# A delta layer whose inverse is built by doubling: X turned from its own transpose, and half a tile in the last level

## The chip, the cores and the metric

The kernel runs on one core of a Trainium2 chip. The metric is the device time of one execution in microseconds; the median of three runs stands for a kernel. One execution was recorded by the hardware profiler, and all rows below are of that one.

## The reference

Two layers run over 16 x 256 tokens of width 128. The first has a Mamba-like branch with an FFT branch beside a mixture of experts; the second, L1, has a delta-rule attention beside a feed-forward part with 4-bit rounding. Only the delta rule matters here:

```python
def step(S, inp):
    q_t, k_t, v_t, b_t = inp
    kS = jnp.einsum('bhk,bhkv->bhv', k_t, S)
    delta = (v_t - kS) * b_t[..., None]
    S = S + jnp.einsum('bhk,bhv->bhkv', k_t, delta)
    o_t = jnp.einsum('bhk,bhkv->bhv', q_t, S)
    return (S, o_t)
```

with 4 heads of 32 channels, normalised q and k, and S starting from zero in each sequence of 256 tokens.

## The kernel before

The kernel does not step through tokens. `layer1` (L1342) cuts each sequence into two chunks of 128 tokens. Inside a chunk all deltas at once are the solution of a triangular system, so the kernel needs the inverse of a unit lower triangular 128 x 128 matrix per chunk and head. It builds it by doubling: level l takes the inverses of the diagonal blocks of 2^(l+1) rows and fills in the off-diagonal blocks of twice the size. M holds the strictly triangular products of keys, X the inverse so far, XT its transpose; both start from the identity plus the first off-diagonal entries (L1787 to L1788). The constant NL is 6, so there are levels 0 to 5, after which XT is complete; it alone is used then (L1502).

A turn (i) of the loop handles two sequences (s = 0 and 1, the groups of the text) with four heads each; there are eight turns. A turn has 16 slots: two blocks (ck = 0, 1: the first and second chunk) of eight. Slot k = 0 of a block makes the products of keys (`bd`, `fm`) and PT, slots k = 1 to 6 are levels l = k - 1, slot k = 7 computes the deltas D, the outputs o and the state S. In a level of the kernel before

- TensorE makes, for each group, four products of M and XT (one per head) in PSUM bank A[s] (L1480);
- ScalarE copies half of the columns, those of the odd blocks, into QT (L1643 to L1644);
- TensorE makes, except in the last level, four products of QT and X in bank A[s] (L1486), which are the new entries of X, and in all levels four products of X and QT in bank C[s] (L1488), which are the new entries of XT;
- VectorE copies them under a mask into X (L1799, not in the last level) and XT (L1800) by `grow` (L1775).

In the rows `a_bank<-a_XT,a_M` is the first kind of product, `a_bank<-a_X,a_QT` the second, for X, and `a_bank<-a_QT,a_X` the third, for XT. Almost all matmuls have the helper's line L1453, all copies of ScalarE L1628, all masked copies L1778. A matmul of f32 shows as two records (x8 is four heads), a transpose as one.

The order on each engine is that of the code: in each slot first `main` (the delta layer), then `tail` (output, residual and layer norm of the turn before), `feed` (the rounded feed-forward part of this turn) and `head` (projection, convolution and normalisation of the next turn). The table AT (L1360) says in which slot each step of these stands, XQ and HQ (L1365) how many steps of the 4-bit rounding VectorE does in a slot. An engine works its queue strictly in this order and waits at semaphores: VectorE for `xx_ready`, TensorE for `x_ready` and `q_out`, ScalarE for `q_ready`. The lines of the rounding are L1852 to L1875, of the convolution L1910 and L1912, of the scaling of the keys L1925 to L1931, of the addition to the output L1901. Each engine's program for the middle six turns is a loop; the first turn has no tail, the last no head of a next one.

Of the kernel before, what the change touches and what calls it, by code (L numbers as in the profile page):

```python
# [14 lines left out]
P = 128  # L15
# [30 lines left out]
AH, AD = 4, 32  # L46
# [1295 lines left out]
def layer1(nc, xn2_dram, xn2T_dram, x1_dram, out_dram, consts):  # L1342
# [12 lines left out]
    NPAIR, ROW, G = B // 2, 2 * L, 4  # L1355
    NL = NLEV - 1
    SLOTS = 2 * (NL + 2)

# [7 lines left out]
    with ExitStack() as ctx:  # L1366
# [42 lines left out]
        A, C = (0, 2), (1, 3)  # L1409
        at = lambda i, ck, s: (i * 2 + ck) * 2 + s  # L1410

        with nc.Block() as block:
# [35 lines left out]
            def _(pe):  # L1448
# [6 lines left out]
                def main(i, slot):  # L1455
# [17 lines left out]
                    elif k <= NL:  # L1473
                        l = k - 1
                        for s in range(2):
                            wait("x_ready", at(i, ck, 0) * (NL + 1) + 2 * l + s + 1)
                            if l == 0:
                                wait("m_out", at(i, ck, s) + 1)
                            for hd in range(AH):
                                ins = mm(bank[:, A[s], hd * P:(hd + 1) * P], M[:, s, hd, :], XT[:, s, hd, :])  # L1480
                            ins.then_inc(s_["q_ready"], 1)
                        for s in range(2):
                            wait("q_out", at(i, ck, 0) * NL + 2 * l + s + 1)
                            if l < NL - 1:
                                for hd in range(AH):
                                    mm(bank[:, A[s], hd * P:(hd + 1) * P], QT[:, s, hd, :], X[:, s, hd, :])  # L1486
                            for hd in range(AH):
                                ins = mm(bank[:, C[s], hd * P:(hd + 1) * P], X[:, s, hd, :], QT[:, s, hd, :])  # L1488
                            ins.then_inc(s_["xx_ready"], 1)
# [133 lines left out]
            def _(act):  # L1623
# [11 lines left out]
                def main(i, slot):  # L1635
# [5 lines left out]
                    elif k <= NL:  # L1641
                        for s in range(2):
                            wait("q_ready", at(i, ck, 0) * NL + 2 * (k - 1) + s + 1)  # L1643
                            copy(cols_h(QT[:, s], 1 << k, 1), cols_h(h4(A[s]), 1 << k, 1)).then_inc(s_["q_out"], 1)  # L1644
                    else:
# [114 lines left out]
            def _(dve):  # L1760
# [19 lines left out]
                def main(i, slot):  # L1780
# [12 lines left out]
                    elif k <= NL:  # L1793
                        l = k - 1
                        for s in range(2):
                            wait("xx_ready", at(i, ck, 0) * NL + 2 * l + s + 1)
                            dve.sem_inc(s_["level_begun"], 1)
                            if l < NL - 1:
                                grow(0, k, X[:, s], cols_h(h4(A[s]), 1 << k, 0))  # L1799
                            grow(1, k, XT[:, s], cols_h(h4(C[s]), 1 << k, 1)).then_inc(s_["x_ready"], 1)  # L1800
                    else:
# [270 lines left out]
```

## Time and profile before

| | us |
|---|---|
| median of three runs | 2739.73 |
| lowest and highest run | 2730.44 to 2741.24 |
| the profiled execution | 2741.3 |
| its span, first to last instruction | 2739.5 |
| TensorE matmuls busy in the span | 2195.1 |
| TensorE weight loads busy (beside matmuls) | 1359.7 |
| VectorE busy | 1952.3 |
| ScalarE busy | 1196.5 |
| GpSimd busy | 907.9 |
| granted TensorE clock, mean of the span | 0.887 |

The busy times are sums over stages that are limited by different things; GpSimd's, for one, lies wholly ahead of the delta layer, whose eight turns fill the last third of the span. So the rows are taken from that stage: windows for the load of the engines, and instructions in order of time for who waits for whom. The clock is given as a share of 2.4 GHz, so 0.50 is 1.2 GHz. A record of a matmul includes the time in which it runs out of the array beside its successor, so the pace of a series is read between the starts of two series.

### The profile page before, as it was taken

The numbers are of one execution on the slowest core, as the hardware profiler recorded it, in microseconds if no ns is written. First come the engines' busy times: TensorE is split into PE (matmuls) and PEld (weight loads), VectorE is DVE, ScalarE is ACT, GpSimd is POOL, SyncE is SP. The second block draws the span as 40 slices with busy tenths as digits, with TensorE's granted clock in tenths as the row PEclk, the third lists the DMA queues.
The fourth block names the chain that finished last, engine by engine and source line by source line (L and its number), as shares of the span: only waits on it lengthen the run. The fifth ranks groups of instructions, "written<-read, shape, count | busy, mean of one in ns | idle before, by whom it ended". The sixth has DMA issues, their size and how long they took to land. (4 is left out here: it accounts for less than half of the span.)

```text
span 2739.5 us, 28065 instructions
## 1 busy us (share of the span) xinstructions
PE 2195.1 (80%) x9417; PEld 1359.7 (50%) x9417; DVE 1952.3 (71%) x2098; ACT 1196.5 (44%) x2026; POOL 907.9 (33%) x549
## 2 busy tenths in 40 slices
PE   3603869899898989989899881278989999899987
PEld 2303624333343433334343330167778887778876
DVE  5710157988889798898979884767768676686765
ACT  1002455646555664655555541434333434333332
POOL 0063035766566575656657670000000000000000
PEclk7856989999899999999999995588989999899998
DMA  7002332333233332323323325300000000000000
GB/s 262 0 22 71 99 116 108 123 118 124 102 139 102 117 120 101 139 102 139 102 108 129 106 82 137 100 1 12 20 1 19 0 19 19 0 19 0 15 12 5
DMA packets 110231, 206.21 MB, mean 75 GB/s; under 512 B 10488, under 2 KB 87475, under 8 KB 93152
## 3 DMA queue, kind: packets, MB, share of 16 engines
q1 hardware_dynamic: 104288, 195.90, 20.2%
q0 software_dynamic: 5888, 9.61, 1.8%
q8 instruction: 31, 0.51, 0.1%
q14 instruction: 24, 0.20, 0.0%
HBM read 181.72 MB, written 27.26 MB: 76 GB/s over the span
## 5 line engine op out<-in xcount | busy, mean ns | idle before, releaser
L400 POOL TENSOR_TENSOR m_h<-m_h,m_crow 128x1024 f32<-128x1024 f32 x256 | 596.4, 2352 | 430.4 <-DVE m_h L707 251.5
L714 DVE TENSOR_TENSOR_SCAN m_h<-m_dA,m_h 128x1024 f32<-128x1024 f32 x256 | 571.9, 2275 | 162.4 <-ACT m_dA L498 159.1
L644 PE MATMUL m_psY<-m_h,mc_ident 128*128 128x512 f32 x768 | 364.7, 612 | 34.3 <-DVE m_h L720 29.9
L498 ACT ACTIVATE m_dA<-m_delta,m_negA 128x510 f32<-128x510 f32 x512 | 325.0, 677 | 107.6 <-DVE m_h L714 106.8
L707 DVE TENSOR_TENSOR m_h<-m_brow,m_dx 128x2048 f32<-128x2048 f32 x128 | 336.8, 2631 | 5.2 <-PE m_psY L644 4.8
L613 PE MATMUL m_psF<-m_G,mc_wf 128*128 128x512 f32 x640 | 300.6, 617 | 16.1 <-ACT m_Z L509 16.1
L644 PEld LDWEIGHTS m_psY<-m_h,mc_ident 128*128 128x128 f32 x768 | 147.8, 194 | 226.7 <-issue 181.2
L1453 PE MATMUL a_bank<-a_XT,a_M 128*128 128x128 f32 x1536 | 208.2, 289 | 46.9 <-DVE a_XT L1778 46.3
L1453 PEld LDWEIGHTS a_bank<-a_XT,a_M 128*128 128x128 f32 x1536 | 193.5, 202 | 66.4 <-DVE a_XT L1778 49.3
L1628 ACT ACTIVATE a_QT<-a_bank 128x256 f32<-128x256 f32 x192 | 74.6, 389 | 347.3 <-PE a_bank L1453 347.3
L613 PEld LDWEIGHTS m_psF<-m_G,mc_wf 128*128 128x128 f32 x640 | 122.4, 196 | 192.7 <-issue 163.3
L1453 PE MATMUL a_bank<-a_QT,a_X 128*128 128x128 f32 x1536 | 201.5, 276 | 0.0
L1453 PEld LDWEIGHTS a_bank<-a_QT,a_X 128*128 128x128 f32 x1536 | 187.6, 194 | 0.0
L1453 PE MATMUL a_bank<-a_X,a_QT 128*128 128x128 f32 x1280 | 175.1, 281 | 0.0
L1453 PEld LDWEIGHTS a_bank<-a_X,a_QT 128*128 128x128 f32 x1280 | 161.8, 198 | 0.0
L1778 DVE COPY_PREDICATED a_X<-lc_levels,a_bank 128x256 f32<-128x256 int32 x160 | 79.5, 497 | 105.7 <-PE a_bank L1453 99.1
L600 PE MATMUL m_psG<-m_xnp,mc_wk 128*128 128x512 f32 x256 | 129.9, 654 | 23.5 <-ACT m_u L461 13.1
L1778 DVE COPY_PREDICATED a_XT<-lc_levels,a_bank 128x256 f32<-128x256 int32 x224 | 118.6, 529 | 19.4 <-PE a_bank L1453 19.4
L613 PE MATMUL m_psF<-mc_dft,m_Z 128*128 128x512 f32 x256 | 116.6, 598 | 1.0 <-ACT m_Z L513 1.0
L613 PE MATMUL m_psF<-mc_dft,m_U 128*128 128x512 f32 x256 | 116.4, 598 | 0.0
L600 PE MATMUL m_psG<-m_u,mc_xp 128*64 128x512 f32 (+1 forms) x128 | 74.1, 710 | 52.7 <-ACT m_dt L463 52.0
L933 POOL DMA_INDIRECT slots_scratch<-r_xbuf,r_ibuf x64 | 63.1, 986 | 136.0 <-issue 133.3
(314 smaller groups left out, 3247.0 us busy)
## 6 DMA issues: line engine op xcount, KB each, us to landing
m_brow<-bc_scratch SPq DMA_DIRECT2D x64, 1024.0 KB, 4.9
m_crow<-bc_scratch SPq DMA_DIRECT2D x64, 1024.0 KB, 4.6
cr_convw<-in_convw SPq DMA_DIRECT2D x1, 5120.0 KB, 22.8
e_w<-in_w SPq DMA_DIRECT2D x16, 256.0 KB, 2.9
slots_scratch<-r_zeros SPq DMA_DIRECT2D x1, 2560.0 KB, 9.4
e_xs<-slots_scratch SPq DMA_DIRECT2D x8, 320.0 KB, 4.9
rows_scratch<-e_ys POOLq DMA_DIRECT2D x8, 320.0 KB, 4.6
xrows<-in_x SPq DMA_DIRECT2D x4, 512.0 KB, 5.1
```

Of the source, the lines that this page charges most:

```text
L400: pool.tensor_tensor(hs, hs, crow[:, g % 2, 2 * k:2 * k + 2, :], ALU.mult).then_inc(hc_done, 1)
L498: ins = act.activation(dA[:, e % 2, n, :, 1:], dr, ACT.Exp, scale=negA[:, r, k:k + 1])
L600: mm = pe.matmul(out, lhsT=lhsT, rhs=rhs, start=start, stop=stop)
L613: mm = pe.matmul(psF[:], lhsT=lhsT, rhs=rhs, start=n == 0, stop=n == len(mms) - 1)
L644: mm = pe.matmul(psY[:, c, :], lhsT=ident[:], rhs=turned(h[:, un % NB, n, :]), start=False, stop=un >= 14 and n == last - 1)
L707: dve.tensor_tensor(h[:, un % NB], brow[:, g % 2], dx[:, r, c, :].unsqueeze(1).broadcast_to([P, 4, ROW]), ALU.mult).then_inc(dbu_done, 1)
L714: dve.tensor_tensor_scan(hq, dA[:, k].rearrange("p n s l -> p (n s l)"), hq, 0.0, ALU.mult, ALU.add).then_inc(scan_done, 1)
L933: pool.indirect_dma_start(slots_dram, bass.IndirectOffsetOnAxis(ap=ibuf[:, b, k, n:n + 1], axis=0), xbuf[:, b, n, :], None, bounds_check=N ...
L1453: return pe.matmul(out, lhsT=lhsT, rhs=rhs, start=start, stop=stop, **kw)
L1628: return act.activation(out, in_, ACT.Copy)
L1778: return dve.copy_predicated(cols_h(T, 1 << k, t), mask.bitcast(I32), source)
```

## The change

In levels 1 to 5 TensorE transposes XT of the group, as it is at the start of the level, into bank C[s], four transposes right behind the products of M and XT; ScalarE copies from there the columns of X that the level before has changed, behind its copy into QT. The products of QT and X, bank A's second use, are gone, and so are VectorE's masked copies into X. Level 0 uses X as it was set up, so it has no transposes. In the last level the two remaining products take 64 of the columns of M and X as weights and stream 64 columns of XT and QT, into 64 partitions of the banks; ScalarE copies 64 partitions into QT, and VectorE writes the quarter of XT by a plain copy. The semaphores `q_ready` and `q_out` count 2 steps in level 0 and 4 in the others; `copies` gives the count.

```diff
-    NL = NLEV - 1
+    NL, H = NLEV - 1, P // 2
...
+        def copies(l, s, turned):
+
+            return s + 1 if l == 0 else 2 + 4 * (l - 1) + 2 * s + 1 + turned
...
                             for hd in range(AH):
-                                ins = mm(bank[:, A[s], hd * P:(hd + 1) * P], M[:, s, hd, :], XT[:, s, hd, :])
+                                if l < NL - 1:
+                                    ins = mm(bank[:, A[s], hd * P:(hd + 1) * P], M[:, s, hd, :], XT[:, s, hd, :])
+                                else:
+                                    ins = mm(bank[0:H, A[s], hd * P + H:(hd + 1) * P], M[:, s, hd, 0:H], XT[:, s, hd, H:P])
                             ins.then_inc(s_["q_ready"], 1)
+                            if l > 0:
+                                for hd in range(AH):
+                                    ins = pe.transpose(bank[:, C[s], hd * P:(hd + 1) * P], XT[:, s, hd, :], ident[:])
+                                ins.then_inc(s_["q_ready"], 1)
                         for s in range(2):
-                            wait("q_out", at(i, ck, 0) * NL + 2 * l + s + 1)
-                            if l < NL - 1:
-                                for hd in range(AH):
-                                    mm(bank[:, A[s], hd * P:(hd + 1) * P], QT[:, s, hd, :], X[:, s, hd, :])
+                            wait("q_out", at(i, ck, 0) * (2 * NL - 1) + copies(l, s, l > 0))
                             for hd in range(AH):
-                                ins = mm(bank[:, C[s], hd * P:(hd + 1) * P], X[:, s, hd, :], QT[:, s, hd, :])
+                                if l < NL - 1:
+                                    ins = mm(bank[:, C[s], hd * P:(hd + 1) * P], X[:, s, hd, :], QT[:, s, hd, :])
+                                else:
+                                    ins = mm(bank[0:H, C[s], hd * P + H:(hd + 1) * P], X[:, s, hd, 0:H], QT[:, s, hd, H:P])
                             ins.then_inc(s_["xx_ready"], 1)
...
                         for s in range(2):
-                            wait("q_ready", at(i, ck, 0) * NL + 2 * (k - 1) + s + 1)
-                            copy(cols_h(QT[:, s], 1 << k, 1), cols_h(h4(A[s]), 1 << k, 1)).then_inc(s_["q_out"], 1)
+                            wait("q_ready", at(i, ck, 0) * (2 * NL - 1) + copies(k - 1, s, False))
+                            rows = slice(0, P if k < NL else H)
+                            copy(cols_h(QT[rows, s], 1 << k, 1), cols_h(h4(A[s])[rows], 1 << k, 1)).then_inc(s_["q_out"], 1)
+                            if k > 1:
+                                wait("q_ready", at(i, ck, 0) * (2 * NL - 1) + copies(k - 1, s, True))
+                                copy(cols_h(X[:, s], 1 << (k - 1), 0), cols_h(h4(C[s]), 1 << (k - 1), 0)).then_inc(s_["q_out"], 1)
...
-                            if l < NL - 1:
-                                grow(0, k, X[:, s], cols_h(h4(A[s]), 1 << k, 0))
-                            grow(1, k, XT[:, s], cols_h(h4(C[s]), 1 << k, 1)).then_inc(s_["x_ready"], 1)
+                            if k < NL:
+                                grow(1, k, XT[:, s], cols_h(h4(C[s]), 1 << k, 1)).then_inc(s_["x_ready"], 1)
+                            else:
+                                dve.tensor_copy(XT[0:H, s, :, H:P], h4(C[s])[0:H, :, H:P]).then_inc(s_["x_ready"], 1)
```

On TensorE, in levels 0 and 1 of block 1, a row being a run of equal instructions (a transpose is a matmul with `lc_ident`), before:

```order
L1453 MATMUL a_bank<-a_XT,a_M 128x128 x8
L1453 MATMUL a_bank<-a_X,a_QT 128x128 x4
L1453 MATMUL a_bank<-a_QT,a_X 128x128 x4
L1453 MATMUL a_bank<-a_X,a_QT 128x128 x4
L1453 MATMUL a_bank<-a_QT,a_X 128x128 x4
L1453 MATMUL a_bank<-a_XT,a_M 128x128 x8
L1453 MATMUL a_bank<-a_X,a_QT 128x128 x4
L1453 MATMUL a_bank<-a_QT,a_X 128x128 x4
L1453 MATMUL a_bank<-a_X,a_QT 128x128 x4
L1453 MATMUL a_bank<-a_QT,a_X 128x128 x4
```

and after, there:

```order
L1457 MATMUL a_bank<-a_XT,a_M 128x128 x8
L1457 MATMUL a_bank<-a_QT,a_X 128x128 x8
L1457 MATMUL a_bank<-a_XT,a_M 128x128 x4
L1491 MATMUL a_bank<-lc_ident,a_XT 128x128 x4
L1457 MATMUL a_bank<-a_XT,a_M 128x128 x4
L1491 MATMUL a_bank<-lc_ident,a_XT 128x128 x4
L1457 MATMUL a_bank<-a_QT,a_X 128x128 x8
```

The products into X are gone, from level 1 on transposes stand behind each group's products with M, and the two products for XT follow each other directly.

On TensorE, from the end of level 4 of block 1 over the down product of the feed-forward part (`a_wdT`) and the last level to the transposes of the keys (`a_tok`), before:

```order
L1453 MATMUL a_bank<-a_QT,a_X 128x128 x4
L1453 MATMUL a_bank<-a_wdT,a_hqT 128x128 x12
L1453 MATMUL a_bank<-a_XT,a_M 128x128 x8
L1453 MATMUL a_bank<-a_QT,a_X 128x128 x8
L1585 MATMUL a_bank<-lc_ident,a_tok 128x128 x12
```

and after:

```order
L1457 MATMUL a_bank<-a_wdT,a_hqT 128x128 x12
L1457 MATMUL a_bank<-a_XT,a_M 64x64 x4
L1491 MATMUL a_bank<-lc_ident,a_XT 128x128 x4
L1457 MATMUL a_bank<-a_XT,a_M 64x64 x4
L1491 MATMUL a_bank<-lc_ident,a_XT 128x128 x4
L1457 MATMUL a_bank<-a_QT,a_X 64x64 x8
L1596 MATMUL a_bank<-lc_ident,a_tok 128x128 x12
```

The last level keeps its 16 products, each over a quarter of the tile, and gets eight transposes between them; its neighbours are the same.

On VectorE, in block 0, the copies of level 0 and level 1 and the rounding steps between them, before:

```order
L1859 TENSOR_TENSOR a_a<-a_a,a_rscale 128x512
L1778 COPY_PREDICATED a_X<-lc_levels,a_bank 128x128x2
L1778 COPY_PREDICATED a_XT<-lc_levels,a_bank 128x128x2
L1778 COPY_PREDICATED a_X<-lc_levels,a_bank 128x128x2
L1778 COPY_PREDICATED a_XT<-lc_levels,a_bank 128x128x2
L1861 TENSOR_SCALAR a_lo<-a_a 128x512
L1863 TENSOR_SCALAR a_hi<-a_a 128x512
L1866 SCALAR_TENSOR_TENSOR a_lo<-a_a,a_lo 128x512
L1778 COPY_PREDICATED a_X<-lc_levels,a_bank 128x64x4
L1778 COPY_PREDICATED a_XT<-lc_levels,a_bank 128x64x4
```

and after:

```order
L1875 TENSOR_TENSOR a_a<-a_a,a_rscale 128x512
L1793 COPY_PREDICATED a_XT<-lc_levels,a_bank 128x128x2 x2
L1877 TENSOR_SCALAR a_lo<-a_a 128x512
L1879 TENSOR_SCALAR a_hi<-a_a 128x512
L1882 SCALAR_TENSOR_TENSOR a_lo<-a_a,a_lo 128x512
L1793 COPY_PREDICATED a_XT<-lc_levels,a_bank 128x64x4 x2
```

The copies into X are gone from this queue, and the rounding steps stand where they stood.

## Rows read from the trace of the kernel before

**Rows 1.** Windows: start:end, length, busy (instructions) per engine, granted clock, DMA.
```profile
core 0: us, PE busy (x) PEld busy (x) DVE busy (x) ACT busy (x) POOL busy (x), PEclk, DMA share, GB/s
2154.27:2270.32 116.05, 104.90 (x750) 93.16 (x750) 81.46 (x143) 44.68 (x101) 0.00 (x0) 0.93 0.04 11
2222.45:2229.27 6.82, 5.66 (x26) 5.66 (x27) 6.43 (x9) 2.20 (x4) 0.00 (x0) 0.50 0.00 0
2277.21:2316.59 39.38, 37.38 (x305) 35.33 (x304) 30.40 (x62) 12.98 (x28) 0.00 (x0) 1.00 0.04 11
```

**Rows 2.** Waits from 1800 us on: total us, times, longest.
```profile
PE a_bank L1453 <- DVE a_XT L1778: 46.3, 24, 3.7
```

**Rows 3.** Groups from 1800 us on: count, busy us, mean ns, idle before, releasers.
```profile
L1778 DVE COPY_PREDICATED a_X<-lc_levels,a_bank 128x256 f32<-128x256 int32 x160 | 79.5, 497 | 105.7 <-PE a_bank L1453 99.1 <-DVE a_a L1859 1.8 <-DVE a_lo L1871 1.7
L1628 ACT ACTIVATE a_QT<-a_bank 128x256 f32<-128x256 f32 x192 | 74.6, 389 | 347.3 <-PE a_bank L1453 347.3
```

**Rows 4.** TensorE in order of time, block 0: start us, us, records [idle before].
```profile
2277.21 1.95 PE L1453 MATMUL a_bank<-a_XT,a_M 128*128 128x128 f32 x16
...
2284.73 2.30 PE L1453 MATMUL a_bank<-a_XT,a_M 128*128 128x128 f32 x16 [2.00 <-DVE a_XT L1778]
...
2310.65 1.95 PE L1453 MATMUL a_bank<-a_XT,a_M 128*128 128x128 f32 x16
...
2314.22 2.53 PE L1453 MATMUL a_bank<-a_wguT,a_xqT 128*128 128x352 f32 x8
2316.59 1.87 PE L1453 MATMUL a_bank<-a_tok,a_XT 128*128 128x32 f32 x16
```

**Rows 5.** VectorE in order of time, end of level 0 of that block.
```profile
2283.38 0.73 DVE L1778 COPY_PREDICATED a_X<-lc_levels,a_bank 128x256 f32<-128x256 int32 x1 [0.24 <-DVE a_a L1859]
2283.91 0.77 DVE L1778 COPY_PREDICATED a_XT<-lc_levels,a_bank 128x256 f32<-128x256 int32 x1
```

**Rows 6.** TensorE in order of time, block 1 of the turn before.
```profile
2214.07 2.29 PE L1453 MATMUL a_bank<-a_XT,a_M 128*128 128x128 f32 x16 [0.73 <-DVE a_XT L1778]
...
2223.61 3.78 PE L1453 MATMUL a_bank<-a_XT,a_M 128*128 128x128 f32 x16 [3.67 <-DVE a_XT L1778]
...
2237.45 1.47 PE L1577 MATMUL a_bank<-lc_ident,a_qkv 128*128 128x128 f32 x12
2238.76 2.03 PE L1453 MATMUL a_bank<-a_XT,a_M 128*128 128x128 f32 x16
...
2258.60 1.50 PE L1585 MATMUL a_bank<-lc_ident,a_tok 128*128 128x128 f32 x12 [1.31 <-DVE a_acc L1901]
```

**Rows 7.** VectorE in order of time, the same block.
```profile
2222.27 0.71 DVE L1778 COPY_PREDICATED a_X<-lc_levels,a_bank 128x256 f32<-128x256 int32 x1
...
2232.74 3.28 DVE L1869 SCALAR_TENSOR_TENSOR a_hi<-a_a,a_hi 128x1408 f32<-128x1408 f32 x2
2236.05 1.62 DVE L1871 SCALAR_TENSOR_TENSOR a_lo<-a_hi,a_lo 128x1408 f32<-128x1408 f32 x1
...
2251.85 0.35 DVE L1925 RECIPROCAL a_ss<-a_ss 128x32 f32<-128x32 f32 x1
...
2256.54 0.45 DVE L1778 COPY_PREDICATED a_XT<-lc_levels,a_bank 128x256 f32<-128x256 int32 x1 [0.40 <-PE a_bank L1453]
...
2257.77 0.68 DVE L1901 TENSOR_TENSOR a_acc<-a_acc,a_bank 128x512 f32<-128x512 f32 x1
```

**Rows 8.** ScalarE in order of time, the same block.
```profile
2247.77 1.86 ACT L1628 ACTIVATE a_hqT<-a_bank 128x256 f32<-128x256 f32 x8
...
2250.94 0.23 ACT L1705 ACTIVATE a_ss<-a_ss 128x32 f32<-128x32 f32 x1
```

**Rows 9.** TensorE at level 1: first turn's block 0, last turn's block 1.
```profile
1819.02 2.40 PE L1453 MATMUL a_bank<-a_XT,a_M 128*128 128x128 f32 x16 [0.27 <-DVE a_XT L1778]
...
2682.79 2.30 PE L1453 MATMUL a_bank<-a_XT,a_M 128*128 128x128 f32 x16 [0.87 <-DVE a_XT L1778]
```

**Rows 10.** TensorE near the start of the span, and the window behind it.
```profile
24.37 3.56 PE L148 MATMUL n_psT<-n_ident,xrows 128*128 128x128 f32 x16 [0.73 <-DVE xrows L114]
...
27.68:31.08 3.40, 1.95 (x18) 1.73 (x16) 0.00 (x0) 2.02 (x3) 0.90 (x1) 1.00 0.76 296
```

## The prediction

> **What bounds the kernel now.** I read the windows first, to find the stage that the change touches and its load, then the waits, then the instructions of one turn in order of time. Only the delta layer is touched, and it runs from about 1807 us to the end, eight turns of 116.05 us [rows 1]. In a turn TensorE (PE) is busy 104.90 us, VectorE (DVE) 81.46, ScalarE (ACT) 44.68. So PE comes first, but it isn't alone: it waited 24 times for DVE's copy into XT, 46.3 us together [rows 2], and around one such wait its clock stood at half for 6.82 us [rows 1]. ACT is the slack engine: ahead of its QT copies it idles 347.3 us in 192 waits [rows 3].
>
> A turn has two blocks (ck = 0 and 1), a block six levels of the inverse (level 0 to 5), a level two groups s. At full clock 32 matmul records take from 2310.65 to 2314.22 [rows 4], 0.112 us each. An f32 matmul is two records, so four heads cost 0.89 us. Twelve transposes, one record each, take from 2237.45 to 2238.76 [rows 6], 0.109 us each; four cost 0.44. A transpose is half a matmul.
>
> **The change, part by part.** Per level PE had 24 matmuls, 5.36 us, and 16 in the last level, 3.57.
> Level 0 loses its 8 X products and gets nothing for them: 3.57, so 1.79 us less. Levels 1 to 4 lose 8 matmuls and get 8 transposes: 4.44, so 0.92 us less each. Level 5 keeps 16 matmuls, now 64 columns loaded and 64 streamed, and gets 8 transposes. No row has 64 of both. The streamed side follows the columns: 352 of them take 2.37 us for 8 records (2314.22 to 2316.59), 0.84 ns a column, which makes 0.054 us for 64; the other bound is the 16 records that load 128 and stream 32, 1.87 us, 0.117 each [rows 4]. I take 0.056, half of a full record, because both sides are halved: 1.79 + 0.87 = 2.67, so 0.90 less. At 0.117 it would be 1.95 us more per block. A block loses 1.79 + 3.68 + 0.90 = 6.37 us of PE work, 16 blocks 102 us. What follows is how much of that reaches the end.
>
> DVE loses 160 copies into X, 79.5 us [rows 3]. ACT gets 160 copies of about 0.39 us, as those into QT [rows 3], 62 us together. Each waits for its transposes, and PE's last product of the group waits for it; behind it in ACT's queue stand the other group's copies. With A = 0.89 and T = 0.44 PE runs A, T, A, T, C, C. The first group's transposes end 1.33 us into the level, its X copy is through about 0.6 us later, and PE asks for it at 2.67. The second is through at about 3.25 and is asked for at 3.56. So I cost them at nothing; PE's own work hides them. ACT's long stretches don't reach the next level by the times below. Without the cover the price is some 0.4 us a level.
>
> The other way round, XT's copy of the first group must be done while PE runs the second group's C, 0.89 us. It starts about 0.15 after its product's end and takes 0.43 in the later levels, so without other DVE work it just fits. What doesn't fit is DVE's rounding and convolution work, queued between the copies. That was so before; PE is now earlier at the same obstacle.
>
> *Block 0* of the turn at 2270, from its first A product at 2277.21 to the products with XT at 2316.59: 39.38 us [rows 4], all at full clock [rows 1]. PE work: 5 x 5.36 + 3.57, two gate/up groups of 2.37, eight transposes 0.87 and an output product 0.89: 36.9; the rest is the wait of 2.00 at 2284.73 [rows 4] and 0.5 of short ones. After: 3.57 + 4 x 4.44 + 2.67 + 6.5 = 30.5. The wait grows: PE is through with level 0 at 2280.78, but DVE takes up the copies at 2283.38 only, right behind its rounding work [rows 5]. XT now stands where X stood, so it ends at 2283.38 + 0.77 = 2284.15 and A starts at 2284.2, 3.4 us idle where it was 2.0. So of level 0's 1.79 us only 0.53 arrives. In the other block an idle of 3.67 us was followed by half clock [rows 1, 6]; here I expect the same for about 3.1 us, which costs 1.55. With 0.5 of short waits: 30.5 + 3.4 + 1.55 + 0.5 = 36.0, so **3.4 us less**. Bounds for the clock: nothing, or twice the 1.55.
>
> *Block 1*, from 2214.07 to the transposes of the keys at 2258.60 [rows 6], is a chain of DVE's. DVE comes to the level's copies at 2222.27 [rows 7]; XT instead of X ends at 2223.04 and A starts 0.56 earlier than 2223.61. PE then has been idle some 5 us and runs at half clock until 2229.27, as before [rows 1]: 6.2 us there do 3.1 of the level's 4.44, and level 1 ends at 2230.6. The second XT copy is done 0.8 later, 2231.4. Behind it DVE has 4.93 us of rounding (2232.74 to 2236.05 + 1.62 [rows 7]): 2236.3. Then XT, and A of level 3 at 2237.0, where it was 2238.76 [rows 6]. Level 3 and the 12 transposes behind it, 5.75: 2242.75. In level 4 ACT's second X copy ends 3.25 later, 2246.0. Behind it ACT has the copies of hT, the table load and the root, 3.40 us (2247.77 to 2250.94 + 0.23 [rows 8]): 2249.4. DVE's scaling of the keys, 4.29 us (2251.85 to 0.40 before 2256.54 [rows 7]), ends at 2253.7; PE's last level is done by then. Two copies into XT of 0.34 each and the addition of 0.68 [rows 7] follow without the waits that stood there: 2255.3 against 2258.60, **3.3 us less**. The halved matmuls bring nothing here.
>
> The rest of a turn is a serial tail that the change leaves alone. A middle turn gains 6.7, six of them 40.2. The first turn's block 0 has no output work of a turn before it and the last turn's block 1 no next turn's convolutions; their waits at level 1 were 0.27 and 0.87 us [rows 9], not 2.00 and 3.67. I take 5.0 for each of these two, between 3.3 and 6.37 and nearer the upper, and 3.3 and 3.4 for the partners: 16.7. **Sum 56.9 us.** The profiled execution took 2741.3 us (span 2739.5), 1.6 over the median 2739.73 of the runs shown (2730.44 to 2741.24): 2741.3 - 56.9 - 1.6 = 2683.
>
> **A rule weighed against the trace.** Sixteen transposes ran alone from 24.37 on at 0.22 us each, twice the 0.109, so at half clock; right after them the trace's record of the clock begins, and from 27.68 to 31.08 it is full [rows 10]. The Trainium skill (TensorE: Matmul & The Clock Gate, Part 4: PE-mode transpose) says the opposite: in transpose mode the full clock doesn't engage, as it doesn't count as PE being busy in the same way. By that rule the fourth rival would come true; the row speaks against it, but it is one row of 3.40 us, and the sum keeps full clock.
>
> **Rivals.**
> 1. *PE alone sets the end:* the whole 102 us arrive, 2638. For it: PE's 104.90 of 116.05. Against: DVE's work ahead of the copies is in the trace and doesn't shrink by more than 0.34 to 0.57 us per X copy.
> 2. *The clock falls longer:* two such stretches in block 0 instead of one (7 turns x 1.6) and halved matmuls at 0.117 (8 x 1.95): 57 - 27 = 30 us, 2710. For it: half clock once lasted 6.82 us.
> 3. *DVE gives nearly nothing back:* its stretches refill every gap, and only some 1 us a turn is left: 2730. Against: the replay above has DVE's stretches in it and PE's and ACT's chains still move up.
> 4. *Slower:* in the levels after the wait, transposes are so much of PE's work that half clock stays to the end of the block. The place is levels 1 to 5 of both blocks. Price: their PE work, 26.9 us in block 0 with what stands between, 25.7 in block 1, doubles; less the 1.55 and 3.1 lost in the forecast, 48 us a turn, of which some 8 hide in waits for DVE. Against a gain of 6.7 that is 33 us a turn slower, 8 turns 270 us: 3000. It decides from 13.4 us more of half clock a turn, since half of each is lost. Against it: the full clock behind sixteen transposes [rows 10], and 12 transposes in a row at 2237.45 at full speed [rows 6].
> That ACT's copies come late (0.4 us in 80 levels, 32 us: 2715) is not separate enough to be a case of its own; it lies in the range.
>
> **How the numbers follow.** Forecast 0.72, rival 1 0.05, rival 2 0.13, rival 3 0.05, rival 4 0.05. A measurement of this kernel can tell about 0.5%, 13.7 us, from no change. Faster: 0.72 + 0.05 + 0.13 = 0.90; same: 0.05; slower: 0.05. Low end of the range: no fall of the clock in block 0 (7 x 1.55) and a return 3.4 us earlier in block 1 (7 x 1.7), 23 us more gain: 2660, and 5 for the short waits, 2655. High end: rival 2 and a part of the late copies, 2716. Outside lie rivals 1, 3 and 4 (0.15).
>
> **What would show it.** A turn of some 109 us instead of 116.05. Four transposes at 0.109 a record between the A products; records of the last level at 0.056. PE's wait at level 1 of block 0 at about 3.4 us, with half clock after it; in block 1 about 5 us. In block 1 no gain beyond the stretches of DVE, and an early block 0. ACT's QT copies followed by X copies with PE not waiting for ACT in the levels. I am wrong if PE waits for a_X, if the last level takes over 4 us, or if the mean granted clock of a turn falls well below 0.93 [rows 1].

## The result, and the profile after

The changed kernel took **2701.73 us** in the median of four runs (2699.73 to 2703.30), the kernel before 2740.28 beside it on the same chip (2730.44 to 2741.24). The ratio is **0.9866, 95% interval 0.9845 to 0.9887**: faster by 38.5 us (1.3%), where 57 were forecast. The profiled execution took 2701.67 us. Its page begins so (span, then busy time, share of the span and count of each engine):

```profile
span 2699.8 us, 26905 instructions
...
PE 2129.0 (79%) x8777; PEld 1277.6 (47%) x8777; DVE 1889.8 (70%) x1938; ACT 1256.6 (47%) x2186; POOL 907.8 (34%) x549
```

TensorE lost 66 us of busy time, VectorE 62.5, ScalarE gained 60, and 39.7 us of the span went. VectorE lost less than the 79.5 us of its 160 copies into X [rows 3], because a copy overlaps the next one (in [rows 5] the second starts 0.53 us after the first, which lasts 0.73), and busy time counts the overlap once. The delta layer, counted from its first products of keys (`a_bank<-a_bd,a_fm`) to the end, went from 932.9 to 890.5 us: **42.4 us less**. The other 2.8 were lost ahead of it, in code that the change doesn't touch: the layer starts 1806.57 us into the span before and 1809.34 after, and in the kernels below, all with the same code ahead, anywhere from 1795.18 to 1810.84. So what follows compares the layer's length, not whole times, wherever a few microseconds count. One execution of each kernel was profiled, so how far a layer's length repeats is not shown; the middle turns of e3, one after the other, lie between 106.1 and 109.9 us.

Two neighbouring middle turns of the kernel after, then four stretches in the later one and in the earlier one's second block, as windows (start:end, length, busy time and instructions of PE, PEld, DVE, ACT, POOL, granted clock, DMA share, GB/s):

```profile
2025.91:2137.90 111.99, 97.39 (x671) 83.34 (x671) 73.58 (x123) 52.20 (x121) 0.00 (x0) 0.90 0.04 12
2137.90:2247.90 110.00, 96.20 (x671) 82.74 (x671) 73.86 (x123) 52.19 (x121) 0.00 (x0) 0.90 0.04 12
2093.71:2099.89 6.18, 6.18 (x29) 6.18 (x30) 4.71 (x6) 1.81 (x5) 0.00 (x0) 0.50 0.00 0
2151.08:2154.49 3.41, 2.94 (x14) 2.95 (x15) 3.27 (x8) 0.61 (x3) 0.00 (x0) 0.50 0.00 0
2175.61:2179.15 3.54, 3.54 (x42) 3.00 (x41) 2.42 (x5) 1.99 (x5) 0.00 (x0) 1.00 0.26 74
2185.22:2188.63 3.41, 3.41 (x9) 1.86 (x9) 3.17 (x6) 1.59 (x5) 0.00 (x0) 0.50 0.00 0
```

A turn took 116.05 [rows 1]; now turns of 112 and 110 alternate. VectorE's busy time in a turn fell by some 7.8 us (81.46 to 73.58 and 73.86), ScalarE's rose by 7.5, TensorE's fell by 7.5 to 8.7. The granted clock of a turn is 0.90 where it was 0.93. The four short stretches are level 1 of block 1 (half clock, as before), level 1 of block 0 (half clock, new), the last level of block 0 (full), and a stretch at the end of block 0 (half, new).

A row of the waits from the layer's start (total us, times, longest), and two groups of the same stretch (count, busy us, mean ns, idle before):

```profile
PE a_bank L1457 <- DVE a_XT L1793: 67.5, 29, 4.9
```

```profile
L1491 PE MATMUL a_bank<-lc_ident,a_XT 128*128 128x128 f32 x640 | 108.3, 296 | 0.0
...
L1639 ACT ACTIVATE a_X<-a_bank 128x256 f32<-128x256 f32 x160 | 62.1, 388 | 22.4 <-PE a_bank L1491 17.1
```

PE's wait for VectorE's copy into XT, 46.3 us before [rows 2], is 67.5: part of what PE saved has become waiting. ScalarE makes the copies into X in 62.1 us, each as long as one into QT [rows 3], and waits 17.1 us for the transposes ahead of them; the list of waits has none of PE for `a_X`.

Block 0 of the turn at 2137.90, TensorE in order of time (start us, us, records, idle before): level 0, level 1, level 2, then the last level.

```profile
2144.59 1.95 PE L1457 MATMUL a_bank<-a_XT,a_M 128*128 128x128 f32 x16
2146.38 1.95 PE L1457 MATMUL a_bank<-a_QT,a_X 128*128 128x128 f32 x16
2151.55 2.08 PE L1457 MATMUL a_bank<-a_XT,a_M 128*128 128x128 f32 x8 [3.22 <-DVE a_XT L1793]
2153.42 1.06 PE L1491 MATMUL a_bank<-lc_ident,a_XT 128*128 128x128 f32 x4
...
2157.93 1.06 PE L1457 MATMUL a_bank<-a_XT,a_M 128*128 128x128 f32 x8
2158.83 0.60 PE L1491 MATMUL a_bank<-lc_ident,a_XT 128*128 128x128 f32 x4
...
2175.61 0.68 PE L1457 MATMUL a_bank<-a_XT,a_M 128*64 128x64 f32 x8
2176.22 0.66 PE L1491 MATMUL a_bank<-lc_ident,a_XT 128*128 128x128 f32 x4
2176.80 0.68 PE L1457 MATMUL a_bank<-a_XT,a_M 128*64 128x64 f32 x8
2177.41 0.66 PE L1491 MATMUL a_bank<-lc_ident,a_XT 128*128 128x128 f32 x4
2178.00 1.22 PE L1457 MATMUL a_bank<-a_QT,a_X 128*64 128x64 f32 x16
2179.15 2.63 PE L1457 MATMUL a_bank<-a_wguT,a_xqT 128*128 128x352 f32 x8
```

These answer to [rows 4]. The wait at level 1 is 3.22 us where it was 2.00. Four transposes take 0.85 us at half clock (2153.42 to 2154.27) and 0.43 at full clock in level 2 (2158.83 to 2159.26). The last level takes 3.54 us, 2175.61 to 2179.15, where it took 3.57 [rows 4].

### The profile page after: what moved, and what is told of

It is laid out like the page before. It is cut to its first block and busy times, and to the rows that moved or that the text cites. A ratio compares the mean times of both kernels' runs of the same rounds, so it can differ in the third digit from the quotient of the medians.

```text
span 2699.8 us, 26905 instructions
## 1 busy us (share of the span) xinstructions
PE 2129.0 (79%) x8777; PEld 1277.6 (47%) x8777; DVE 1889.8 (70%) x1938; ACT 1256.6 (47%) x2186; POOL 907.8 (34%) x549
## 5 line engine op out<-in xcount | busy, mean ns | idle before, releaser
L1457 PE MATMUL a_bank<-a_XT,a_M 128*128 128x128 f32 (+1 forms) x1536 | 212.3, 287 | 67.5 <-DVE a_XT L1793 67.5
L1457 PEld LDWEIGHTS a_bank<-a_XT,a_M 128*128 128x128 f32 (+1 forms) x1536 | 191.7, 199 | 89.9 <-DVE a_XT L1793 71.4
L1457 PE MATMUL a_bank<-a_QT,a_X 128*128 128x128 f32 (+1 forms) x1536 | 177.8, 269 | 0.0
L1793 DVE COPY_PREDICATED a_XT<-lc_levels,a_bank 128x256 f32<-128x256 int32 x192 | 99.0, 543 | 112.5 <-PE a_bank L1457 108.5
L1457 PEld LDWEIGHTS a_bank<-a_QT,a_X 128*128 128x128 f32 (+1 forms) x1536 | 169.6, 185 | 2.7 <-ACT a_QT L1639 2.7
L1457 PE MATMUL a_bank<-a_bd,a_fm 128*128 128x512 f32 x192 | 105.9, 710 | 7.2 <-ACT a_wdT L1639 3.7
L1491 PE MATMUL a_bank<-lc_ident,a_XT 128*128 128x128 f32 x640 | 108.3, 296 | 0.0
L1793 DVE COPY_PREDICATED a_X<-lc_levels,a_M 128x256 f32<-128x256 int32 x32 | 23.6, 737 | 116.0 <-ACT a_M L1639 115.7
```

The costliest lines, as they stand in the source:

```text
L1457: return pe.matmul(out, lhsT=lhsT, rhs=rhs, start=start, stop=stop, **kw)
L1491: ins = pe.transpose(bank[:, C[s], hd * P:(hd + 1) * P], XT[:, s, hd, :], ident[:])
L1793: return dve.copy_predicated(cols_h(T, 1 << k, t), mask.bitcast(I32), source)
```

## Experiments

Each kernel ran beside the kernel before on the same chip, and the ratio is against that. There were four such groups, with medians of the kernel before of 2740.28 us (after), 2741.60 (e1 to e4), 2740.65 (e5 to e9) and 2731.93 (e10 to e12, two runs each). "Layer" is the delta layer's length in the profiled execution, "half clock" the time in it at 1.2 GHz, "block 0" and "block 1" the mean length of that block over the six middle turns, all in us.

| kernel | median us | ratio (95%) | layer | half clock | block 0 | block 1 |
|---|---|---|---|---|---|---|
| before | 2740.28 | 1 | 932.9 | 154.7 | 53.67 | 62.40 |
| after | 2701.73 | 0.9866 (0.9845 to 0.9887) | 890.5 | 190.8 | 52.77 | 58.20 |
| e1_full_last | 2705.56 | 0.987 (0.9841 to 0.99) | 901.3 | 198.2 | 54.73 | 57.95 |
| e2_half_only | 2711.71 | 0.9913 (0.9882 to 0.9944) | 905.1 | 123.5 | 52.44 | 60.24 |
| e3_fill_mm | 2665.46 | 0.9728 (0.9694 to 0.9762) | 865.4 | 107.7 | 50.94 | 56.29 |
| e4_fill_tr | 2674.42 | 0.9752 (0.9714 to 0.979) | 866.3 | 111.9 | 50.93 | 56.25 |
| e5_ident_mm | 2765.66 | 1.009 (1.0066 to 1.0114) | 954.7 | 196.9 | 58.36 | 61.16 |
| e6_tail_later | 2690.70 | 0.9833 (0.9801 to 0.9866) | 887.0 | 153.1 | 51.77 | 58.97 |
| e7_fill_tail | 2657.47 | 0.9715 (0.9679 to 0.975) | 857.9 | 55.8 | 50.77 | 55.94 |
| e9_fill_later | 2658.57 | 0.9723 (0.9682 to 0.9763) | 855.3 | 66.8 | 51.37 | 54.32 |
| e10_fill_block0 | 2687.88 | 0.9832 (0.9773 to 0.9892) | 877.0 | 150.0 | 50.97 | 58.38 |
| e11_fill_block1 | 2678.51 | 0.9798 (0.9706 to 0.989) | 875.5 | 121.2 | 52.72 | 56.62 |
| e12_fill_full | 2680.56 | 0.9806 (0.9744 to 0.9868) | 872.9 | 98.1 | 51.48 | 57.04 |

### The two halves of the change apart

**e1_full_last:** the kernel after with whole tiles in the last level.

```diff
-                                if l < NL - 1:
-                                    ins = mm(bank[:, C[s], hd * P:(hd + 1) * P], X[:, s, hd, :], QT[:, s, hd, :])
-                                else:
-                                    ins = mm(bank[0:H, C[s], hd * P + H:(hd + 1) * P], X[:, s, hd, 0:H], QT[:, s, hd, H:P])
+                                ins = mm(bank[:, C[s], hd * P:(hd + 1) * P], X[:, s, hd, :], QT[:, s, hd, :])
...
-                            rows = slice(0, P if k < NL else H)
+                            rows = slice(0, P)
```

(likewise for the product with M and VectorE's copy).

> The changed kernel, but with whole tiles in the last level (128 columns loaded and streamed, VectorE's masked copy). In the changed kernel a halved record takes 0.072 to 0.075 us (8 records from 2175.61 to 2176.21, 16 from 2178.00 to 2179.15), not 0.056. Theory: the last level grows from 3.54 to 4.44 us; that arrives in block 0 alone, 8 x 0.9 = 7 us: 2709, and block 1 stays as it is, since VectorE sets it. Rival: the extra half clock at the end of block 0 in every other turn comes from the narrow streams; then it goes away, and the kernel is 2702 to 2705.

**e2_half_only:** the kernel before with the narrow last level alone; X is still multiplied and copied as before.

```diff
-                                ins = mm(bank[:, C[s], hd * P:(hd + 1) * P], X[:, s, hd, :], QT[:, s, hd, :])
+                                if l < NL - 1:
+                                    ins = mm(bank[:, C[s], hd * P:(hd + 1) * P], X[:, s, hd, :], QT[:, s, hd, :])
+                                else:
+                                    ins = mm(bank[0:H, C[s], hd * P + H:(hd + 1) * P], X[:, s, hd, 0:H], QT[:, s, hd, H:P])
```

> The kernel before with the halved last level alone (no transposes, X still copied by VectorE). Theory: the last level takes 2 x 0.60 + 1.15 = 2.35 us instead of 3.57, in block 0 1.2 us less in each of 8 turns, in block 1 nothing: 2730. Rival: the narrow streams let the clock fall at the end of block 0, and it is 2735 to 2740.

The transposes alone take 31.6 us off the layer (932.9 to 901.3), the narrow tiles alone 27.8, both 42.4. On top of the transposes the narrow tiles are worth 10.8 us, all of it in block 0 (1.96 a turn); in block 1 the whole tiles cost nothing (57.95 against 58.20). Of the 1.96 us, 0.83 lie in block 0's levels (37.97 against 37.14), near the 0.9 expected; the rest lies at the block's borders, where the clock now falls at the end of block 0 in every middle turn. So the rival, that the narrow streams cause this fall, is out. By whole times e1 and the kernel after can't be told apart: the two intervals cover each other.

That the halves don't add up was not foreseen, and e2 missed its expectation: block 1 became 2.16 us shorter where nothing was expected. Block 1 of e2, TensorE in order of time:

```profile
2088.75 3.63 PE L1453 MATMUL a_bank<-a_XT,a_M 128*128 128x128 f32 x16 [3.68 <-DVE a_XT L1785]
...
2095.79 2.28 PE L1453 MATMUL a_bank<-a_XT,a_M 128*128 128x128 f32 x16
...
2117.67 1.15 PE L1453 MATMUL a_bank<-a_XT,a_M 128*64 128x64 f32 x16
2118.82 1.15 PE L1453 MATMUL a_bank<-a_QT,a_X 128*64 128x64 f32 x16
```

In the kernel before, level 2 of the turn at 2154.27 starts so:

```profile
2231.76 2.28 PE L1453 MATMUL a_bank<-a_XT,a_M 128*128 128x128 f32 x16
```

Level 1 takes 7.04 us (2088.75 to 2095.79), where the kernel before took 8.15 (2223.61 [rows 6] to 2231.76) behind the same wait: half clock lasted 3.41 us in it instead of 6.83. The edit doesn't touch level 1, so these 1.1 us a turn come from when the clock returned, and no run shows why it returned earlier. The other part is the last level itself: with the products of X still there, VectorE's copy behind it waits for PE in block 1 (0.40 us in the kernel before [rows 7]), so its length counts. So without the transposes the edit is worth 27.8 us, where the expected 2730 meant some 10; with them, block 1 no longer waits for PE there.

### What the half clock costs, and whether transposes cause it

**e3_fill_mm:** 12 idle matmuls behind level 0 in block 0, 20 in block 1; nobody reads their result, and the rest is the kernel after.

```diff
+                        if l == 0:
+                            for f in range(12 if ck == 0 else 20):
+                                mm(bank[:, A[f % 2], 0:P], M[:, f % 2, f % AH, :], M[:, f % 2, f % AH, :])
```

> The changed kernel with idle matmuls added on TensorE behind level 0: 12 in block 0 (2.7 us), 20 in block 1 (4.5 us), M with M into a bank that the next level overwrites; nothing reads them. Theory: the half clock in level 1 comes from the idle of 3.2 and some 5 us ahead of it; filled, the clock stays full, block 0 gains about 1.5 us a turn, block 1 1 to 3: some 2680. Rival: half clock there costs nothing, as VectorE sets the pace (2702), or the fillers delay level 1 (over 2702).

**e4_fill_tr:** the same gaps filled by 24 and 40 idle transposes.

```diff
+                        if l == 0:
+                            for f in range(24 if ck == 0 else 40):
+                                pe.transpose(bank[:, A[f % 2], 0:P], M[:, f % 2, f % AH, :], ident[:])
```

> The same fill with transposes instead of matmuls, 24 in block 0 (2.6 us) and 40 in block 1 (4.4 us). Theory: transposes hold the clock as matmuls do, so the granted clock in level 1 is full and the time is that of the fill with matmuls within 3 us. Rival, by the Trainium skill's page TensorE: Matmul & The Clock Gate, Part 4: in transpose mode the full clock doesn't engage; then level 1 stays at half clock and the time is 2700 or more.

Level 1 of block 0, TensorE in e3:

```profile
2131.97 2.84 PE L1457 MATMUL a_bank<-a_M 128*128 128x128 f32 x24
2135.36 1.16 PE L1457 MATMUL a_bank<-a_XT,a_M 128*128 128x128 f32 x8 [0.54 <-DVE a_XT L1796]
2136.35 0.60 PE L1491 MATMUL a_bank<-lc_ident,a_XT 128*128 128x128 f32 x4
```

and in e4, with the window from that level's start:

```profile
2136.38 2.78 PE L1503 MATMUL a_bank<-lc_ident,a_M 128*128 128x128 f32 x24
2139.77 1.16 PE L1457 MATMUL a_bank<-a_XT,a_M 128*128 128x128 f32 x8 [0.60 <-DVE a_XT L1796]
```

```profile
2139.77:2143.18 3.41, 3.41 (x30) 3.41 (x31) 3.27 (x7) 1.59 (x4) 0.00 (x0) 1.00 0.00 0
```

The level begins no earlier: 6.96 us lie between the starts of level 0 and level 1 with the fillers (e3: 2128.40, 2135.36), and as many without (2144.59, 2151.55). But the clock stays full, the first eight records take 0.99 instead of 1.87 us, and block 0 from its first A product to the products with XT takes 35.62 us instead of 37.15. In block 1 level 1 takes 5.3 us instead of 7.5. The layer is 25.1 us shorter, which is near the some 22 expected; the median fell by 36, but this execution also came to the layer 7.6 us earlier (1801.76 against 1809.34). The interval lies below that of the kernel after.

Transposes do this as well as matmuls: the layers of e3 and e4 differ by 0.9 us, their half clock by 4.2. The medians are 9.0 us apart, where at most 3 were expected, but their intervals cover each other; of the 5.1 us between the two profiled executions 4.3 stand ahead of the layer. The Trainium skill (TensorE: Matmul & The Clock Gate, Part 4: PE-mode transpose) says that full clock doesn't engage in transpose mode. The trace disagrees as far as keeping it goes: 24 transposes alone in the gap, with 1.00 granted behind them; e4 doesn't test whether transposes bring it about.

**e5_ident_mm:** X turned by an f32 matmul with the identity instead of a transpose.

```diff
-                                    ins = pe.transpose(bank[:, C[s], hd * P:(hd + 1) * P], XT[:, s, hd, :], ident[:])
+                                    ins = mm(bank[:, C[s], hd * P:(hd + 1) * P], XT[:, s, hd, :], ident[:])
```

> The changed kernel with each transpose of XT made as an ordinary f32 matmul of XT with the identity: two records instead of one, the same data for ScalarE. Theory: a transpose costs half a matmul and nothing else is special about it; levels 1 to 4 go from 4.44 to 5.33 us, the last one up by 0.9 as well, which arrives in block 0 (4.4 us a turn) and in part in block 1: 2735 to 2750, the gain of the change is gone. Rival: transposes are what lets the clock fall; then the half clock of level 1 (3.4 us in block 0, 6.8 us in block 1) goes away and the kernel is near 2715.

```profile
2186.74 1.06 PE L1457 MATMUL a_bank<-a_XT,a_M 128*128 128x128 f32 x8
2187.63 1.06 PE L1457 MATMUL a_bank<-lc_ident,a_XT 128*128 128x128 f32 x8
2188.52 1.06 PE L1457 MATMUL a_bank<-a_XT,a_M 128*128 128x128 f32 x8
```

Four identity matmuls take 0.89 us (2187.63 to 2188.52), four transposes 0.43. The kernel becomes slower than before, by more than expected, and its half clock is that of the kernel after (196.9 against 190.8). So the transposes aren't what lets the clock fall; and without the half-priced record the change loses 21.8 us of the layer (954.7 against 932.9) instead of gaining 42.4, though VectorE is rid of its copies in e5 too.

### Moving VectorE's work instead

**e6_tail_later:** the steps of the output work one slot later, so that VectorE reaches the copies of level 0 earlier.

```diff
-    AT = dict(dve_sq=0, act_rms=1, dve_on=1, pe_oT=2, act_oT=2, pe_y=3, dve_res=3, act_std=4, dve_ln=5, pe_xqT=4,
+    AT = dict(dve_sq=1, act_rms=2, dve_on=2, pe_oT=3, act_oT=3, pe_y=4, dve_res=4, act_std=5, dve_ln=6, pe_xqT=4,
```

> The changed kernel with the output and layer norm of the turn before one slot later (squares in slot 1 instead of 0, and so on to slot 6): VectorE has 1.6 us less ahead of level 0's copies in block 0. Theory: the wait of level 1 falls from 3.2 to 1.7 us there and the clock doesn't fall behind it: 3 us a turn in seven turns, 2680. Rival: the moved work meets the copies of later levels and the time comes back there: 2702.

```profile
2143.61 1.16 PE L1457 MATMUL a_bank<-a_XT,a_M 128*128 128x128 f32 x8 [1.57 <-DVE a_XT L1793]
...
2155.45 1.16 PE L1457 MATMUL a_bank<-a_XT,a_M 128*128 128x128 f32 x8 [2.24 <-DVE a_XT L1793]
...
2157.14 1.91 PE L1457 MATMUL a_bank<-a_XT,a_M 128*128 128x128 f32 x8
```

The wait at level 1 falls from 3.22 to 1.57 and the clock stays; a wait of 2.24 appears at level 3, and the clock falls there (eight records 1.71 us, 2157.14 to 2158.85). The layer gains 3.5 us only. The median is 11 us lower than that of the kernel after; in the profiled execution 9.4 us of the difference stand ahead of the layer (it starts at 1799.96 instead of 1809.34).

### How far the fillers carry

**e10_fill_block0** and **e11_fill_block1** have the fillers of one block alone; **e12_fill_full** is e3 with e1's whole tiles; **e7_fill_tail** is e3 with six more behind the last level of block 1 and twelve ahead of the wait for D there; **e9_fill_later** is e7 with e6's table and six instead of twelve in block 0. The lines that e7 adds:

```diff
+                        fills = {0: (12, 20), NL - 1: (0, 6)}.get(l, (0, 0))[ck]
+                        for f in range(fills):
+                            mm(bank[:, A[f % 2], 0:P], M[:, f % 2, f % AH, :], M[:, f % 2, f % AH, :])
...
+                        if ck == 1:
+                            for f in range(12):
+                                mm(bank[:, A[f % 2], 0:P], M[:, f % 2, f % AH, :], M[:, f % 2, f % AH, :])
```

In e10 the counts of level 0 are (12, 0), in e11 (0, 20), in e9 (6, 20); e10 and e11 have no fillers in the last level and leave out the second loop.

> The changed kernel with the 12 idle matmuls behind level 0 of block 0 alone. Counted from the first products of keys to the end the layer takes 890.5 us in the changed kernel and 865.4 with both fills. Theory: block 0's half clock costs 1.5 us a turn in level 1, 11 us over the turns with it, and its fill also ends the second fall at the end of the block: 875 to 880 for the layer. Rival: the fills work only together, through the phase in which the clock steps; then this one alone gives under 5 us.

> The changed kernel with the 20 idle matmuls behind level 0 of block 1 alone. Theory: they end the half clock of 6.8 us in level 1, of which the chain over VectorE hides a part: 1.5 to 2 us in each of 8 turns, layer 875 to 880. Rival: VectorE's rounding hides all of it, 890.

> Both fills, and whole tiles in the last level: what the halved last level is worth when the clock doesn't fall at level 1. Theory: 0.9 us in both blocks of 8 turns, so the layer takes 865 + 14 = 879 us. Rival: it is worth what it was between the changed kernel and the one with whole tiles, 10.8 us, or less where VectorE sets block 1: 872.

> The kernel with idle matmuls behind level 0, with more of them in the tail of block 1: 6 behind the last level and 12 ahead of the wait for D (2.8 us idle there). Theory: the half clock of 10.2 us at the end of each turn goes away; the products with D and the first products of keys then take 3 us less a turn: 2640. Rival: the narrow products (32 columns) let the clock fall whatever stands between, or ScalarE's 4.2 us of copies set the tail: 2660 to 2666.

> Both together: output and layer norm one slot later, 6 instead of 12 idle matmuls behind level 0 of block 0, the rest as in the kernel with the filled tail. Theory: the wait of level 1 in block 0 shrinks by 1.5 us a turn beside the full clock: 10 us below the kernel with the filled tail. Rival: the rounding sets block 0, no difference.

Block 0's fillers take 13.5 us off the layer, block 1's 15.0, as expected of either, and both 25.1: nearly a sum. These are layers of one execution each; by whole times e10, e11 and e12 can't be told from the kernel after. With the clock held, the narrow tiles are worth 7.5 us (872.9 against 865.4), about half of what was expected. e7 takes another 7.5 us off the layer. In the turn shown it holds full clock through block 1; in four of the six middle turns the clock falls in that block's last 0.6 to 1.5 us. The windows of the turn and of its second block:

```profile
2006.64:2113.67 107.03, 102.10 (x771) 87.96 (x771) 73.42 (x123) 52.29 (x121) 0.00 (x0) 0.97 0.05 14
2057.58:2113.67 56.09, 52.01 (x423) 46.73 (x422) 38.60 (x59) 29.04 (x69) 0.00 (x0) 1.00 0.06 15
```

It was expected to reach 2640 and didn't. At the start of five turns PE stands for 1.85 to 3.02 us and the profile shows nothing that it waits for ("issue"); in the kernels before and after, e3 and e9 these waits are 0.37 us:

```profile
2113.67 0.67 PE L1457 MATMUL a_bank<-a_bd,a_fm 128*128 128x512 f32 x1 [1.85 <-issue]
```

```profile
PE a_bank L1457 <- issue: 11.0, 5, 3.0
```

Where such a wait is missing, at the ends of the first and the seventh turn, block 1 from the transposes of the keys on takes 9.67 and 9.87 us instead of e3's 11.73 and 11.92, and in e9 9.71 in the mean of the middle turns. So the filled tail is worth some 2 us a turn there, and in e7 most of it is lost again in those waits; what causes them is open. At 2657.47 e7 is the fastest median seen, 0.9715 of the kernel before and clear of the kernel after (0.9845 to 0.9887), though its interval covers that of e3. e9 can't be told from it: 2658.57, with intervals that cover each other, and a layer 2.6 us shorter, where 10 were expected. e9 has the short tail, but the clock falls inside block 0, whose levels take 37.30 us instead of 35.62.

## Why the prediction was right or wrong, point by point

Direction, mechanism and range held; the forecast was 18.7 us too low (2683 against 2701.73). By the profiled executions 56.9 us of gain were forecast and 42.4 came in the layer, less 2.8 ahead of it. That the miss isn't larger is in part luck: block 1 gained 0.9 us a turn more than forecast, which hides part of what was missing elsewhere. The six middle turns, in us, means (block start to first A product, to the products with XT or the transposes of the keys, to the next block):

| stretch | before | after | forecast | measured |
|---|---|---|---|---|
| block 0, up to A | 6.89 | 7.39 | 0 | +0.50 |
| block 0, levels | 39.38 | 37.15 | -3.4 | -2.23 |
| block 0, rest | 7.41 | 8.25 | 0 | +0.84 |
| block 1, up to A | 6.12 | 5.67 | 0 | -0.45 |
| block 1, levels | 44.53 | 40.83 | -3.3 | -3.70 |
| block 1, rest | 11.76 | 11.70 | 0 | -0.06 |
| turn | 116.08 | 110.98 | -6.7 | -5.10 |

- **The transposes: right.** 0.109 us a record at full clock, half of a matmul, and behind PE's own work ScalarE's 160 copies cost nothing in the levels. e5 shows that without this half price the whole gain is gone. In the last level alone a short wait for a copy into X seems to stand: the second group's product of QT and X starts at 2178.54, 0.06 us after ScalarE's second copy into X has ended, and the eight records ahead of it (from 2178.00) take 0.54 us, where the pace inside a series, 0.058 us, makes 0.46.

```profile
2178.10 0.38 ACT L1639 ACTIVATE a_X<-a_bank 128x256 f32<-128x256 f32 x1 [0.21 <-PE a_bank L1491]
2178.54 0.68 PE L1457 MATMUL a_bank<-a_QT,a_X 128*64 128x64 f32 x8
```

- **The wait in block 0: right.** An idle of 3.4 us was forecast and 3.22 measured; half clock of 3.1 us was forecast and 3.41 measured. Its price of 1.55 is what e3 gives back: 1.53 in the levels of block 0.
- **The last level: the record right, the changes of width missing.** Forecast 2.67 us a block; measured 3.54. Inside a series the halved record has the forecast size: of the first eight, the second starts at 2175.71 and the eighth at 2176.06, six steps of 0.058 us where 0.056 were forecast.

```profile
2175.71 0.57 PE L1457 MATMUL a_bank<-a_XT,a_M 128*64 128x64 f32 x7
2176.06 0.22 PE L1457 MATMUL a_bank<-a_XT,a_M 128*64 128x64 f32 x1
2176.22 0.33 PE L1491 MATMUL a_bank<-lc_ident,a_XT 128*128 128x128 f32 x1
```

  What the forecast put at nothing is the change between operands of 64 and of 128 columns, as the transposes stand between the narrow series: the first transpose comes 0.16 us behind the last narrow record instead of 0.06, and the weight loader stands still between the series:

```profile
2176.21 0.42 PEld L1491 LDWEIGHTS a_bank<-lc_ident,a_XT 128*128 128x128 f32 x4
2176.80 0.54 PEld L1457 LDWEIGHTS a_bank<-a_XT,a_M 128*64 128x64 f32 x8 [0.17 <-issue]
```

  So eight narrow records take 0.61 us from series to series (2175.61 to 2176.22) instead of 0.46, and four transposes 0.58 (2176.22 to 2176.80) instead of 0.44. 32 records at 0.058 and the transposes at 0.87 make 2.73; the other 0.8 us stand almost wholly at these changes, some 0.15 each. Why the loader stands there, no run shows. The 0.87 us by which the level is over its forecast are most of the 1.2 by which block 0's levels fell short; the rest is spread over short waits. The 0.072 to 0.075 in the expectation of e1 divide a whole series by its records and so hold the changes too.
  The Trainium skill (TensorE: Matmul & The Clock Gate, Part 2, LDWEIGHTS: loading the stationary operand) has the time of a load go with its columns. Inside a series the trace agrees: a record, load and matmul, takes 0.058 us with 64 columns and 0.112 with 128.
  The forecast's upper bound of 0.117 was itself read from the length of a row, which includes the last record's way out of the array; by the starts, 2316.59 [rows 4] to the next row, it is 0.107:

```profile
2318.30 1.06 PE L1453 MATMUL a_bank<-a_D,a_PT 128*128 128x32 f32 x8
```

- **Block 1 as a chain of VectorE's: right.** In the turn at 2025.91 the steps of the forecast stand so on TensorE (level 0, 1, 3 and 4, then the transposes of the keys):

```profile
2084.75 2.29 PE L1457 MATMUL a_bank<-a_XT,a_M 128*128 128x128 f32 x16 [0.71 <-DVE a_XT L1793]
...
2093.71 2.08 PE L1457 MATMUL a_bank<-a_XT,a_M 128*128 128x128 f32 x8 [4.89 <-DVE a_XT L1793]
...
2107.51 1.16 PE L1457 MATMUL a_bank<-a_XT,a_M 128*128 128x128 f32 x8 [0.37 <-DVE a_XT L1793]
...
2113.80 1.06 PE L1457 MATMUL a_bank<-a_XT,a_M 128*128 128x128 f32 x8
...
2126.17 1.50 PE L1596 MATMUL a_bank<-lc_ident,a_tok 128*128 128x128 f32 x12 [1.53 <-DVE a_acc L1917]
```

  The wait at level 1 is 4.89 us (forecast "some 5"). Counted from the first A product at 2084.75, level 3 begins 22.76 us later (forecast 22.93), level 4 29.05 (28.68), and the transposes of the keys 41.42 (41.2). "The halved matmuls bring nothing here" held (e1).
- **Half clock at the borders of block 0: not in the forecast.** In every other middle turn, and in the last, it reaches further into the first products of keys (8.06 to 8.28 us up to A instead of 6.7); in the others it returns at the end of block 0, at 2185.22 in the window above, and costs 1.7 us there. Rival 2 had a second stretch in block 0; it was half right. In the turns with this second fall block 1, which begins later counted from block 0's first A product (46.1 us instead of 44.7), then takes 57.1 instead of 59.3 us, which fits a block whose time VectorE's work sets: that work is further ahead by then. So the fall at the end of block 0 is hidden and the one at its start is not: turns of 110 and 112.
- **First and last turn.** Forecast 8.3 and 8.4, measured 9.0 and 2.8. In the last turn's block 1, VectorE has none of the next turn's convolutions, but PE still waits for it 2.08 us at level 1 (0.87 before [rows 9]) and falls to half clock there; block 1 gained 2.15 where 5.0 were taken without a replay, and block 0 0.65 where 3.4 were.
- **The sum:** middle turns 30.6 for 40.2, first turn 9.0 for 8.3, last turn 2.8 for 8.4; 42.4 for 56.9. Over the six middle turns 7.0 us are missing in block 0's levels and 8.0 at its borders, and block 1 has 5.5 more; the last turn lacks 5.6, and the first has 0.7 more.
- **The rivals.** PE alone (2638) fell by the 67.5 us of waits. VectorE giving nothing back (2730) fell by block 1. The slower one (3000) fell by e4 and by the full clock in level 2.
- **The signs of being wrong.** The last level stayed under 4 us. The granted clock of a turn fell to 0.90; with the 3.1 us of half clock that the forecast has in block 0, its own turn of 109 us comes to some 0.91 (an estimate from 0.93 of 116.05 us). Of waits of PE for `a_X` there is only the one above, of under 0.1 us.

Left open: why the clock falls at 2185.22, where PE had been busy since the last level. It isn't the narrow tiles (e1 shows it in every middle turn) nor transposes as such (e5 shows it too). With block 0's fillers alone it was gone from the middle turns (e10), with block 1's alone as well (e11); in e3, e4, e6, e7, e9 and e12 it came in some of them. That turns alternate by where the half clock of the turn before ends fits the traces, but no run set that end by itself.

## What to carry to other kernels

Where an f32 product only makes the transpose of something at hand, a transpose cost half of it here, and moving the copy to the engine with slack cost nothing in the levels, as the tensor engine's own work covered it. What the tensor engine then saves must be replayed against the other engines' queues: of the 102 us of its work that were to go, 42 arrived; 14 weren't saved at all (0.87 in each of 16 last levels), and most of the rest became waits at the same copies and half clock behind them. Two waits of 3 to 5 us on TensorE were worth filling with idle work here: the fillers brought 25.1 us more, where moving the other engine's work (e6) mostly moved the wait. And narrow records are best kept together: in this kernel each change of width cost some 0.15 us, more than two narrow records. No run has an order of the last level with fewer changes.

## What the runs showed of the hardware

- Transposes hold a full granted clock as matmuls do: 111.9 and 107.7 us of the layer at half clock with either as filler, 190.8 with none.
- Inside a series 64 columns loaded and 64 streamed take 0.058 us an f32 record, 128 and 128 take 0.112, about twice that. A change between the two widths costs some 0.15 us more (an estimate from the 3.54 us of the last level), so series of eight narrow records come to 0.61 us instead of 0.46.
- The layer's start moved by up to 15.7 us between executions of kernels with the same code ahead of it (1795.18 to 1810.84), more than several of the differences studied here.
